# Softmax normalization split between VectorE and GpSimd, the output product three steps later, routing on unscaled rows

**Trace summary.** How to read it: one execution, slowest core, us unless ns; L and a number is a source line. 1 busy time by engine, 2 the same in 40 slices (tenths; PEclk the granted TensorE clock), 3 DMA queues, 4 the chain that set the end, 5 groups by cost and what they waited for, 6 DMA issues and landing times.

```text
span 1004.6 us, 21316 instructions
## 1 busy us (share of the span) xinstructions
PE 821.2 (82%) x7672; PEld 541.5 (54%) x7672; DVE 771.5 (77%) x1525; ACT 542.2 (54%) x841; POOL 425.6 (42%) x366
## 2 busy tenths in 40 slices
PE   3679999999988788888787788878977783699990
PEld 2458888888876534444343344433432221488880
DVE  6879999999995478788868787888786344377773
ACT  2458888888876424464543244534544653366650
POOL 3410000000004701276388578557547774167762
PEclk9789999999999879899899799998997986799995
DMA  9203544636432359999100000000000000222215
GB/s 324 100 1 138 223 187 167 244 137 236 175 136 43 87 185 157 152 151 146 51 1 2 17 23 27 1 4 26 7 1 6 18 12 1 54 77 68 76 57 204
DMA packets 57632, 93.44 MB, mean 93 GB/s; under 512 B 4748, under 2 KB 49000, under 8 KB 53690
## 3 DMA queue, kind: packets, MB, share of 16 engines
q1 hardware_dynamic: 53754, 85.20, 31.7%
q0 software_dynamic: 3776, 6.88, 2.0%
HBM read 63.60 MB, written 24.27 MB: 87 GB/s over the span
## 4 chain that ended last, share of the span: by engine, by line
PE 38%; DVE 37%; issue 14%; POOL 6%; ACT 2%; DMA 2%; SPq 0%; DVEq 0%; POOLq 0%; ACTq 0%
DVE cm L1084 8%; PE ps L1545 6%; PE ps L1705 6%; PE ps L1527 6%; DVE U L979 6%; PE ps L1495 5%; DVE tmp L972 5%; PE ps L1558 3%; PE ps L1717 3%; DVE OT L1111 2%; DVE OT L1112 2%; POOL slot_outs L655 1%; PE ps L1416 1%; POOL tmp L538 1%; POOL half_bytes L542 1%
## 5 line engine op out<-in xcount | busy, mean ns | idle before, releaser
L1084 DVE TENSOR_REDUCE cm<-ps 128x2 f32<-128x512 f32 (+1 forms) x364 | 223.0, 665 | 69.5 <-PE ps L1495 68.5
L787 ACT ACTIVATE tmp<-ps 128x1024 f32<-128x1024 f32 (+1 forms) x104 | 101.4, 978 | 123.1 <-PE ps L1527 93.6
L1416 PE MATMUL ps<-half_bytes 128*128 128x256 f16 x1014 | 140.5, 276 | 1.4 <-DVE half_bytes L944 1.4
L1429 PE MATMUL ps<-Qs,U 128*128 128x257 f16 x676 | 131.8, 275 | 4.5 <-DVE U L979 2.8
L1495 PE MATMUL ps<-Ks,Qs 128*128 128x256 f16 (+1 forms) x728 | 119.6, 288 | 11.5 <-DVE cm L1084 11.5
L538 POOL TENSOR_TENSOR tmp<-tmp 128x512 f32<-128x512 f32 x13 | 16.5, 1266 | 253.5 <-DVE tmp L1065 253.5
L1431 PE MATMUL ps<-Qs,U 128*128 128x129 f16 x676 | 122.5, 221 | 0.0
L1527 PE MATMUL ps<-Qs,Ks 128*128 128x512 f16 (+1 forms) x364 | 120.3, 405 | 1.2 <-DVEq L1106 1.2
L708 ACT ACTIVATE tmp<-ps 128x512 f32<-128x512 f32 x169 | 100.9, 597 | 33.9 <-PE ps L1416 33.2
L972 DVE SCALAR_TENSOR_TENSOR tmp<-adj_bytes,tmp 128x512 f32<-128x512 int32 x169 | 115.4, 683 | 3.8 <-ACT tmp L708 3.1
L979 DVE TENSOR_TENSOR U<-tmp,U 128x512 f16<-128x512 f32 x169 | 115.3, 682 | 0.1
(11 more groups left out here) (179 smaller groups left out, 1402.8 us busy)
## 6 DMA issues: line engine op xcount, KB each, us to landing
adj_bytes<-in_adj SPq DMA_DIRECT2D x26, 1664.0 KB, 10.2
slot_rows<-blank SPq DMA_DIRECT2D x6, 2405.0 KB, 41.8
half_bytes<-in_w SPq DMA_DIRECT2D x3, 1536.0 KB, 9.9
Qs<-slot_rows SPq DMA_DIRECT2D x33, 130.0 KB, 2.2
adj_bytes<-in_rope SPq DMA_DIRECT2D x1, 3328.0 KB, 11.7
Qs<-half_bytes SPq DMA_DIRECT2D x24, 64.0 KB, 2.0
slot_outs<-Qs POOLq DMA_INDIRECT x66, 2.7
X<-in_x SPq DMA_DIRECT2D x2, 512.0 KB, 7.6
```

Of the source, the lines that this page charges most:

```text
L787: act.activation(dst, pair, ACT.Exp, scale=SCALE).then_inc(e_ready, 1)
L1084: dve.tensor_reduce(cm[:, t, 2 * g:2 * g + 2, j:j + 1].rearrange("p h j -> p (h j)"), row_bank(a_seen)[:, 0:2 * keys].rearrange("p (h k) - ...
L1416: ins = pe.matmul(ps[:, m % GRING, w * BT:(w + 1) * BT], qa[:, 0, jt * P:(jt + 1) * P], ka[:, 1, i * BT:(i + 1) * BT], start=(k == 0), sto ...
L1429: pe.matmul(bank[:, 0:HW16], Gh[m % GRING][:, at:at + P], H16[:, 2 * j + w, :], start=(j == 0 and w == 0), stop=False, skip_group_check=True)
```

**Timings so far.**

- time, median of 3 (lowest, highest): 1004.18 us (1004.18, 1009.08)
- the profiled execution: time / span: 1007.19 us / 1004.6 us
- TensorE matmul, busy in the span: 821.2 us, 82%
- VectorE: 771.5 us, 77%
- ScalarE: 542.2 us, 54%
- GpSimd: 425.6 us, 42%
- 420 to 790 us (370 us of the attention stage), busy: TensorE 306.2, VectorE 290.6, ScalarE 170.0, GpSimd 240.2 us
- granted TensorE clock there: 0.93

**Reference program.**

```python
h = rmsnorm(u, ln1_w)
q, k, v = rope(h @ wq.T), rope(h @ wk.T), h @ wv.T          # 4 query heads, 2 key heads, 32 wide
scores = where(causal, q @ k.T / sqrt(32), -1e30)
y = softmax(scores) @ v
u = u + y @ wo.T
flat = rmsnorm(u, ln2_w)
probs = softmax(flat @ router_w.T)                          # 8 experts, the best 2 of each token
out = u + sum over the two experts of share * ((silu(flat @ w1.T) * (flat @ w3.T)) @ w2.T)
```

**Patch.** VectorE inverts the softmax sums in two halves, at steps 1 and 2 of the next block; GpSimd does the product with them, at its step 3. The output product moves from step 2 to step 5 (counted from 0, or the last step of a short block), its addition to U one step later, the moments of the result from step 4 to step 7, and with them the routing of each group by three steps. The router multiplies the rows of U without the RMS factor (no `nb` tile any more), and the logits are scaled by it as they are kept. The causal mask is added after the scores, and only over the 128 columns of each head where it isn't zero. In the diff two hunks that only take out the tile `nb` and add the semaphore `ot_inverse` are left out.

```diff
...
@@ -306,13 +306,22 @@
 
             return ps[:, (0, 1, 7)[a % 3], :]
 
+        def out_slot(i):
+
+            return min(5, slots(i) - 1)
+
+        def outs_from(b):
+
+            return tile_number(b + 1, out_slot(b + 1)) + 2
+
         def pair_number(i, k):
 
-            return tile_number(i, k) + max(0, i - 1) + (1 if i > 0 and k > 3 else 0)
+            n = tile_number(i, k)
+            return n + sum(outs_from(b) <= n for b in range(LAST))
 
         def out_number(b):
 
-            return pair_number(b + 1, 3) + 1 if b + 1 < NB else tile_number(NB, 0) + LAST
+            return outs_from(b) + b if b < LAST else tile_number(NB, 0) + LAST
 
         def summed_at(i, p):
 
@@ -335,7 +344,7 @@
             return ps[:, 2 + r % 2 * 2:4 + r % 2 * 2, :]
 
         def stats_slot(i):
-            return min(4, slots(i) - 1)
+            return min(7, slots(i) - 1)
 
         LAST = NB - 1
         AHEAD = 3
@@ -549,6 +558,11 @@
                     rope_add(i)
 
 
+            def normal_values(b):
+
+                pool.wait_ge(ot_inverse, 2 * (b + 1))
+                pool.tensor_tensor(OT[:, 0:BT], OT[:, 0:BT], OT[:, BT:2 * BT], ALU.mult).then_inc(ot_normal, 1)
+
             def pair_sum(i, p):
 
                 n = tile_number(i, 2 * p)
@@ -600,7 +614,7 @@
 
                 t0 = 2 * b
                 done = 5 * b + g + 1
-                pool.wait_ge(norm_ready, P4N + b + 1)
+                pool.wait_ge(turned, P4N + b + 1)
                 pool.wait_ge(f_step, done + 4)
                 pool.tensor_tensor(U[:, t0:t0 + 2, :], U[:, t0:t0 + 2, :], X1[:, t0:t0 + 2, :],
                                    ALU.add).then_inc(f_step, 1)
@@ -636,12 +650,15 @@
 
             for i in range(NB):
                 for k in range(slots(i)):
+                    if i > 0 and k == 3:
+                        normal_values(i - 1)
                     if k % 2 == 1 and k < 2 * i:
                         pair_sum(i, k // 2)
                     n = tile_number(i, k)
                     if weight_of(n):
                         low_half(n)
                     routing_along(n)
+            normal_values(LAST)
             place_rows(LATER)
             f_scaled(LATER, LAST)
             f_halves(LATER, LAST)
@@ -1105,11 +1122,11 @@
                 dve.wait_ge(rows_read, a_seen)
                 dve.sem_inc(negm_done, 1)
 
-            def normal_values(b):
+            def inverse_sums(b, t):
 
                 dve.wait_ge(ot_ready, b + 1)
-                link(dve.reciprocal(OT[:, BT:2 * BT], OT[:, BT:2 * BT]))
-                dve.tensor_tensor(OT[:, 0:BT], OT[:, 0:BT], OT[:, BT:2 * BT], ALU.mult).then_inc(ot_normal, 1)
+                part = OT[:, BT + t * P:BT + (t + 1) * P]
+                dve.reciprocal(part, part).then_inc(ot_inverse, 1)
 
             def add_output(b):
 
@@ -1151,11 +1168,6 @@
                 dve.reciprocal(RSTD[:, t0:t1], stat[:, 2, t0:t1]).then_inc(roots_ready, 1)
                 dve.wait_ge(roots_ready, g + 1)
 
-            def rms_normalized(b):
-                wait(dve, turned, P4N + b)
-                dve.tensor_tensor(nb_[:, :, :], U[:, 2 * b:2 * b + 2, :],
-                                  rows(RSTD[:, 2 * b:2 * b + 2], C), ALU.mult).then_inc(norm_ready, 1)
-
             def weighted_turn(b):
 
                 nonlocal a_seen
@@ -1169,8 +1181,9 @@
             def keep_logits(b):
                 nonlocal a_seen
                 dve.wait_ge(a_ready, a_seen + 1)
-                link(dve.tensor_copy(LG[:, 2 * b:2 * b + 2, :],
-                                     row_bank(a_seen)[:, 0:2 * NE].rearrange("p (t e) -> p t e", t=2)))
+                link(dve.tensor_tensor(LG[:, 2 * b:2 * b + 2, :],
+                                       row_bank(a_seen)[:, 0:2 * NE].rearrange("p (t e) -> p t e", t=2),
+                                       rows(RSTD[:, 2 * b:2 * b + 2], NE), ALU.mult))
                 dve.sem_inc(lg_kept, 1)
                 dve.sem_inc(rows_read, 1)
                 a_seen += 1
@@ -1279,15 +1292,12 @@
                     mean_squares(g)
                 if d == 2:
                     inverse_roots(g)
-                    rms_normalized(GROUPS[g][0])
                 b = turned_at(g, d)
                 if b is not None:
                     weighted_turn(b)
                 b = routed_at(g, d)
                 if b is not None:
                     keep_logits(b)
-                    if b + 1 < GROUPS[g][1]:
-                        rms_normalized(b + 1)
                 d -= chosen_at(g)
                 if d == 0:
                     shifted_logits(g)
@@ -1305,26 +1315,26 @@
             for i in range(NB):
                 for k in range(slots(i)):
                     n = tile_number(i, k)
-                    if i > 0 and k == 3:
-                        add_output(i - 1)
                     for b, f, last in row_fills(n):
                         row_max(b, *fill_of(b, f))
                         if last:
                             block_max()
                     for b in last_filled(n - 1):
                         negated_max(b)
-                    if i > 0 and k == 1:
-                        normal_values(i - 1)
+                    if i > 0 and k in (1, 2):
+                        inverse_sums(i - 1, k - 1)
+                    if i > 0 and k == min(out_slot(i) + 1, slots(i) - 1):
+                        add_output(i - 1)
                     if i > 0 and k == stats_slot(i):
                         out_moments(i - 1)
                     routing_along(n)
-            normal_values(LAST)
+            for t in range(2):
+                inverse_sums(LAST, t)
             add_output(LAST)
             out_moments(LAST)
             mean_squares(LATER)
+            weighted_turn(LAST)
             inverse_roots(LATER)
-            rms_normalized(LAST)
-            weighted_turn(LAST)
             keep_logits(LAST)
             shifted_logits(LATER)
             first_choice(LATER)
@@ -1487,14 +1497,15 @@
                 bank = row_bank(a_filled)
                 diagonal = j == b
                 keys = P if diagonal and t == 0 else BT
-                if diagonal:
-                    pe.matmul(bank[:, 0:2 * keys], ident16,
-                              maskA[:, t, :].rearrange("p (h k) -> p h k", h=2)[:, :, 0:keys],
-                              start=True, stop=False, skip_group_check=True)
                 for h in range(2):
                     ins = pe.matmul(bank[:, h * keys:(h + 1) * keys], Qs[:, b, 2 * g + h, t * P:(t + 1) * P],
-                                    Ks[:, g, j * BT:j * BT + keys], start=not diagonal, stop=True,
+                                    Ks[:, g, j * BT:j * BT + keys], start=h == 0 or not diagonal, stop=not diagonal,
                                     skip_group_check=True)
+                if diagonal:
+                    late = slice(keys - P, keys)
+                    ins = pe.matmul(bank[:, 0:2 * keys].rearrange("p (h k) -> p h k", h=2)[:, :, late], ident16,
+                                    maskA[:, t, :].rearrange("p (h k) -> p h k", h=2)[:, :, late],
+                                    start=False, stop=True, skip_group_check=True)
                 ins.then_inc(a_ready, 1)
                 a_filled += 1
 
@@ -1527,8 +1538,8 @@
                     ins = pe.matmul(out_, Ks[:, g, j * BT + u * P:j * BT + (u + 1) * P],
                                     Qs[:, i, 2 * g:2 * g + 2, q0:BT], start=True, stop=k >= 2)
                     if k < 2:
-                        ins = pe.matmul(out_, ident16,
-                                        maskB[:, u, :].rearrange("p (h q) -> p h q", h=2)[:, :, q0:BT],
+                        ins = pe.matmul(out_.rearrange("p (h q) -> p h q", h=2)[:, :, 0:P], ident16,
+                                        maskB[:, u, :].rearrange("p (h q) -> p h q", h=2)[:, :, q0:q0 + P],
                                         start=False, stop=True)
                 ins.then_inc(s_ready, 1)
 
@@ -1579,10 +1590,10 @@
             def turn_rows(b):
 
                 nonlocal a_filled
-                pe.wait_ge(norm_ready, P4N + b + 1)
+                pe.wait_ge(out_step, b + 1)
                 wait(pe, rows_read, a_filled - 2)
                 for t in range(2):
-                    ins = pe.transpose(row_bank(a_filled)[:, t * P:(t + 1) * P], nb_[:, t, :], ident)
+                    ins = pe.transpose(row_bank(a_filled)[:, t * P:(t + 1) * P], U[:, 2 * b + t, :], ident)
                 ins.then_inc(a_ready, 1)
                 pe.wait_ge(a_ready, a_filled + 1)
                 pe.sem_inc(turned, 1)
@@ -1666,7 +1677,7 @@
                             sums(i, 2 * p)
                     if k >= 2 * i:
                         sums(i, k)
-                    if i > 0 and k == 2:
+                    if i > 0 and k == out_slot(i):
                         through_wo(i - 1)
                     next_scores(i, k)
             through_wo(LAST)
```

(4 more changed lines are left out.)

**Effect.** Run time went down by 1.5%.

The changed kernel takes 989.63 us (median of 4, 988.47 to 990.97), against 1004.18 us before: 14.55 us less, a ratio of 0.985 with a 95% interval of 0.981 to 0.988. That lies inside the forecast range; the gain is three quarters of the 20 us forecast. The profiled execution's span fell from 1004.6 to 987.3 us.

The account below looks back on a forecast made before the run. The prediction took the attention stage, where TensorE and VectorE take turns, as the bound: 22 us gained there, 3 us lost in the last block, 1 us gained in the tail; 1004 - 22 + 3 - 1 = 984 us, between 973 and 997.

Parts of the forecast that it names:

- GpSimd's product: Attention stage: GpSimd takes over VectorE's product in its idle time, at about 0.73 us, estimated from its 128x256 addition.
- what other waits take back: Attention stage: a deduction of 3 us from the gain, for other waits.
- freed time of VectorE and TensorE counted once, as 22 us: Attention stage: VectorE's freed 30 us and TensorE's freed 22 us overlap, so together they gain 22 us.
- some 3 us: Attention stage: further gain from the earlier boundaries and the narrower masks together, some 3 us.
- with the output product at the sixth step, TensorE should not meet the inverse at all: Block boundaries: TensorE's idle behind VectorE's inverse and product, 22.1 us over nine boundaries, goes.
- The way to end slower: GpSimd's product, waiting for the inverse, delays pair sums, 2.35 us per boundary; last block loses 5 us; about 1013 us; slower 0.04.
- The corrections: Two terms outside the 22 us gain: plus 3 us in the last block, minus 1 us in the tail.
- the last block: End of the attention stage: GpSimd's new product and group 2's later scatters add 3 us.
- the tail: GpSimd's product replaces VectorE's of 0.44 us, and turned rows no longer wait for the roots: minus 1 us.

**Why the prediction was right in direction and 6 us off.**

**The main cause.** Two groups of edits save 13 to 14 us each. The router on unscaled rows with the narrower masks, put alone into the kernel before, saved 14.4 us (989.7 us); GpSimd's product with the later output step, added to them, a further 12.9 us (976.8 us). Both times were measured with the load of the third expert matrix, W2, in the middle of the six stores that blank the slots. In the change as made that load stands behind all six, and one new wait, for W2, gives 12.8 us back (989.6 us). 27.3 - 12.8 = 14.5 us, the measured gain.

**The step that failed: what other waits take back.** The prediction allowed 3 us. The wait for W2 alone took 12.8 us by the medians (some 11 us by the two traces), of which TensorE's idle time is 9.8 us; behind it TensorE worked 5.5 us at the lower clock level (0.50). That wait did not exist before, for W2 had landed 7 us before ScalarE came for it; moving the load in the kernel before changed nothing (1004.18 us). In the changed kernel ScalarE came 19 us earlier, and W2 landed no earlier. A stage that gets 19 us faster runs into every transfer whose slack is less.

**The second step that failed: freed time of VectorE and TensorE counted once, as 22 us.** The prediction took the normalized rows on VectorE as covered by TensorE's stop behind the product. They lie in other steps: the router on unscaled rows alone saved 8.0 us while TensorE's stop of 31.5 us stood untouched. And the masks, put with the earlier boundaries at "some 3 us", carried about 6 us. The part at the boundaries, to which the prediction gave the 22 us, added only 12.9 us to router and masks. There too other waits took more back than 3 us: with it TensorE's stop of 31.5 us fell by 27.9 us, but its whole idle time between the first and the last exponential fell only from 80.4 to 67.3 us; the waits for free banks, for one, rose from 14.7 to 19.6 us. The same terms with nothing taken back make 23 us (22 + 3 - 3 + 1), where 27.3 us were measured. So one error was 4 us too few gained, the other 10 us too few taken back. That they partly cancelled is luck; by itself the second would have put the time at 994 us, still inside the range.

**Right, but for a half of the reason: "with the output product at the sixth step, TensorE should not meet the inverse at all".** It hardly does: its idle time there fell from 31.5 to 3.6 us over the stage. But the step alone gains nothing. With it, and inverse and product left on VectorE, the kernel took 1009.8 us: TensorE met VectorE's 4 us of work as full banks (32.3 us of waits instead of 11.5). And with GpSimd's product, but the output product at the old step, it took 1010.0 us, since the result comes later by that way and TensorE waited 40.4 us for it. Only both together gain the 12.9 us. The inverse in halves was not tried apart from GpSimd's product, so what each of these two gives is not shown.

**Right: GpSimd's product.** Estimated at 0.73 us from an addition of the same shape, it took 0.726 us. The way to end slower, that GpSimd's pair sums are held up by the inverse, did not come about: although GpSimd idled 17.0 us before nine of the products, TensorE's waits for pair sums came to 4.7 us over the stage, against 1.9 us in the kernel before.

**The corrections, near in size, one of them without its reason shown.** In the last block the lead fell from 19.7 us to 17.2 us by the start times of the exponentials, against 3 us forecast. But with W2's load moved and nothing else, where the last block is that of the kernel before, the same comparison loses 1.6 us there (3.9 to 2.3 us); so it is not shown that the new product and the later scatters cost the 2.5 us. In the tail, from the end of the last copy of values and sums to the scaled logits, it took 9.8 us before and 8.4 us after, against 1 us forecast. With router and masks alone it took 7.5 us, so the turned rows gain about 2 us and the split normalization gives about 1 us back.

**What to carry to other kernels.**

Before counting a stall as won, ask what the waiting engine meets next if the work it waited for is still done by the same engine: here a later consumer only turned a wait for a product into a wait for a bank, until the work itself moved. For every transfer that the faster stage consumes, compare its landing time with the time at which the consumer now comes; a bulk store that nobody waits for belongs behind, not ahead of, such a load in the same queue (12.8 us here, and nothing while the load still had 7 us of slack). Two savings may be counted once only if they lie in the same steps.

**What the runs showed of the hardware that was not expected.**

A tiny operation of VectorE took 7.43 us. The timeline of the kernel after, VectorE and GpSimd near 774 us, with the waits that follow on ScalarE and TensorE:

```profile
771.74 2.37 POOL L575 TENSOR_TENSOR H<-H 128x1024 f32<-128x1024 f32 x1
...
773.60 7.43 DVE L903 TENSOR_TENSOR stat<-st 128x2 f32<-128x2 f32 x1
774.05 2.36 POOL L575 TENSOR_TENSOR E_last<-E_last,tmp 128x1024 f32<-128x1024 f32 x1
...
776.36 2.36 POOL L575 TENSOR_TENSOR tmp<-tmp 128x1024 f32<-128x1024 f32 x1
...
778.68 2.33 POOL L575 TENSOR_TENSOR tmp<-tmp,H 128x1024 f32<-128x1024 f32 x1
...
782.45 0.30 ACT L681 ACTIVATE stat<-stat,bias 128x2 f32<-128x2 f32 x1 [3.65 <-DVE stat L1163]
...
785.23 1.08 PE L1556 MATMUL ps<-H,V 128*32 128x256 f32 x8 [6.06 <-ACT H L804]
```

The addition of two columns, whose median over the program is 0.17 us, starts while GpSimd is in one pair sum and ends at 781.0 us, with the last of the three that follow it. VectorE's product of 128x256 in the kernel before, 1.98 us on average over nine boundaries and 0.44 us at the end, where GpSimd's sums were over, fits the same reading. The Trainium skill, "SBUF — State Buffer", section "Who interferes with whom", says that a VectorE instruction with two inputs in SBUF contends with a GpSimd instruction that reads SBUF; the trace agrees, and shows a wait that outlasts three such instructions. In the kernel before, the longest of these additions took 4.44 us:

```profile
791.20 4.44 DVE L886 TENSOR_TENSOR stat<-st 128x2 f32<-128x2 f32 x1
...
797.05 0.30 ACT L664 ACTIVATE stat<-stat,bias 128x2 f32<-128x2 f32 x1 [1.35 <-DVE stat L1146]
...
799.82 1.03 PE L1545 MATMUL ps<-tmp,V 128*32 128x256 f32 x8 [3.76 <-ACT tmp L787]
```

ScalarE waited 1.35 us for what hangs on it, and TensorE stood idle 3.76 us behind ScalarE; with the later routing steps these waits are 3.65 and 6.06 us.

TensorE's clock fell after one short stop too: it stood idle 2.85 us behind the product in one boundary of the kernel before, and the next 4 us, 734 to 738 us, had a mean granted clock of 0.64. In the kernel with the later step alone a stop of 2.92 us was followed by 4.4 us at 1.00. The two stretches, in that order:

```profile
734.00:738.00 4.00, 3.89 (x21) 1.75 (x22) 3.38 (x7) 1.02 (x1) 0.00 (x0) 0.64 0.00 0
```

```profile
733.60:738.00 4.40, 4.20 (x41) 1.96 (x42) 3.69 (x7) 1.34 (x2) 1.15 (x1) 1.00 0.00 0
```

The Trainium skill, "TensorE: Matmul & The Clock Gate", Part 1, says that activity releases the throttle; the stretches after the 9.8 us stop (0.50, then 0.97) agree, while the two short stops, of the same length, differ.
